# Exponentials and masked products in two pieces of 1024 columns instead of four of 512

### What does this kernel compute?

```python
# layer 0
Ws = 0.5 * (W + W.T); K = Ws * sigmoid(U @ U.T)
d = rsqrt(maximum(K.sum(-1), 1e-12)); x = x + w_scale * (K * d[:, None] * d[None, :]) @ h
# layer 1
h = inp @ W; lh = leaky_relu(h, 0.2)
e = (lh @ a[:64])[:, None] + (lh @ a[64:])[None, :]
dj = 0.8 * adj + 0.2 * e
attention = softmax(where(dj > 0, dj, -1e12), axis=1)
x = x + relu(attention @ h)
```

### What does the change do?

The exponentials of a tile and its masked products are done in two pieces of 1024 columns instead of four of 512. Each piece fills the whole of `exps`, so there is one buffer: an exponential waits for the masked product before it, and a masked product for the exponential before it. On VectorE a slot is now: logits of tile j, second half of tile j-1, total of tile j-1, gate products and other work, first half of tile j; its reciprocal comes at the head of the next slot. On ScalarE the second half of tile j-1 comes first in the slot, ahead of `weigh`. At the end of a batch the first gate products of the batch after next move between the two halves of tile 15, and all four `src_out` copies are made in slot 15. `WIDE` is 1024 and `WIDES` is 2; `part_sum` has two columns a tile.

```diff
@@ -490,27 +492,26 @@
                 dve.wait_ge(s_adjt[j % ADJT_SLOTS], 16 * (TILES // ADJT_SLOTS * b + j // ADJT_SLOTS + 1))
                 if j == 0:
                     dve.wait_ge(s_drained, work_base(b) + W_SRC + 4)
+                    if not (isinstance(b, int) and b == 0):
+                        dve.wait_ge(s_flag, b)
                 dve.sem_inc(s_begun, 1)
                 a = adjt[j % ADJT_SLOTS][:, :]
                 nc.vector.tensor_tensor_reduce(a, a, src_row[:, :], -0.8, 3.0e38, ALU.add, ALU.min,
                                                low[:, j:j + 1]).then_inc(s_t, 1)
 
-            def masked(b, j, chunks):
-
-                if j == 0 and 0 in chunks:
+            def masked(b, j, h):
+
+                if j == 0 and h == 0:
                     dve.wait_ge(s_drained, work_base(b) + W_DST + 2)
-                for q in chunks:
-                    dve.wait_ge(s_e, CHUNKS * (TILES * b + j) + q + 1)
-                    a = adjt[j % ADJT_SLOTS][:, q * CHUNK:(q + 1) * CHUNK]
-                    nc.vector.scalar_tensor_tensor(a, a, dst[:, j:j + 1], exps[:, (q % 2) * CHUNK:(q % 2 + 1) * CHUNK],
-                                                   ALU.is_lt, ALU.mult,
-                                                   part_sum[:, 4 * j + q:4 * j + q + 1]).then_inc(s_p, 1)
+                dve.wait_ge(s_e, WIDES * (TILES * b + j) + h + 1)
+                a = adjt[j % ADJT_SLOTS][:, h * WIDE:(h + 1) * WIDE]
+                nc.vector.scalar_tensor_tensor(a, a, dst[:, j:j + 1], exps[:, :], ALU.is_lt, ALU.mult,
+                                               part_sum[:, WIDES * j + h:WIDES * j + h + 1]).then_inc(s_p, 1)
 
             def total(b, j):
 
-
-                dve.wait_ge(s_p, CHUNKS * (TILES * b + j + 1))
-                nc.vector.tensor_scalar(summed[:, :], part_sum[:, 4 * j:4 * j + 4], 1.0, TINY, ALU.mult, ALU.add,
+                dve.wait_ge(s_p, WIDES * (TILES * b + j + 1))
+                nc.vector.tensor_scalar(summed[:, :], part_sum[:, WIDES * j:WIDES * (j + 1)], 1.0, TINY, ALU.mult, ALU.add,
                                         accum_out=total_sum[:, j:j + 1]).then_inc(s_z1, 1)
...
@@ -542,8 +543,8 @@
                     if l0 and j == J_CENTER:
                         dve.wait_ge(s_x1, b + 2)
                         mean(2 * (b + 1) + 1, x1_next)
-                    if j >= 2:
-                        masked(b, j - 1, (0, 1))
+                    masked(b, j - 1, 1)
+                    total(b, j - 1)
                     if l0 and j == TILES - 1:
                         leaky(b + 1)
                     if l0 and j == J_NORM:
@@ -552,26 +553,24 @@
                         make_k(b + 1, K_IN.get(rows[0], []))
                     if j == TILES - 1:
                         flags(b)
-                    masked(b, j - 1, (2, 3))
                     for r in rows[1:]:
                         make_k(b + 1, K_IN.get(r, []))
                     if more and j == J_NEXT:
                         dve.wait_ge(s_x, 16 * (b + 3))
                         mean(2 * (b + 2), x_in[:, :])
-                    total(b, j - 1)
+                    masked(b, j, 0)
                 invert(b, TILES - 2)
-                masked(b, TILES - 1, (0, 1))
+                if more:
+                    make_k(b + 2, [0])
                 if l0:
                     logits(b + 1, 0)
-                masked(b, TILES - 1, (2, 3))
+                masked(b, TILES - 1, 1)
                 total(b, TILES - 1)
                 invert(b, TILES - 1)
                 if more:
-                    make_k(b + 2, [0])
+                    make_k(b + 2, [1])
                 if l0:
-                    masked(b + 1, 0, (0, 1))
-                if more:
-                    make_k(b + 2, [1])
+                    masked(b + 1, 0, 0)
                 if more:
                     variance(2 * (b + 2))
...
-            def exponentials(b, j, chunks):
+            def exponentials(b, j, h):
 
                 act.wait_ge(s_t, TILES * b + j + 1)
-                for q in chunks:
-                    if j > 0 or q >= 2:
-
-                        act.wait_ge(s_p, CHUNKS * (TILES * b + j) + q - 1)
-                    nc.scalar.activation(exps[:, (q % 2) * CHUNK:(q % 2 + 1) * CHUNK],
-                                         adjt[j % ADJT_SLOTS][:, q * CHUNK:(q + 1) * CHUNK], ACT.Exp,
-                                         bias=low[:, j:j + 1], scale=-1.0).then_inc(s_e, 1)
+                if not (isinstance(b, int) and b == 0 and j == 0 and h == 0):
+                    act.wait_ge(s_p, WIDES * (TILES * b + j) + h)
+                nc.scalar.activation(exps[:, :], adjt[j % ADJT_SLOTS][:, h * WIDE:(h + 1) * WIDE], ACT.Exp,
+                                     bias=low[:, j:j + 1], scale=-1.0).then_inc(s_e, 1)
...
@@ -737,23 +733,22 @@
             def step(b, l0, more):
                 for j in range(1, TILES):
                     rows = ROWS_AT.get(j, []) if l0 else []
+                    exponentials(b, j - 1, 1)
                     if j >= 2:
                         weigh(b, j - 2)
                     if rows:
                         row_begin(b + 1, rows[0])
-                    if j >= 2:
-                        exponentials(b, j - 1, (2, 3))
+                    exponentials(b, j, 0)
                     if l0 and j == J_AGG:
                         agg_out(b + 1)
                     if l0 and j == J_TURN:
                         activ_t(b + 1)
                     if l0 and j == TILES - 1:
-                        src_out(b + 1, (0, 1))
+                        src_out(b + 1, range(4))
                     if rows:
                         row_end(b + 1, rows[0])
                     for r in rows[1:]:
                         row_begin(b + 1, r)
-                    exponentials(b, j, (0, 1))
                     for r in rows[1:]:
                         row_end(b + 1, r)
                     if l0 and j == J_CENTER:
@@ -762,18 +757,15 @@
                         hidden_t_out(b + 1)
                     if l0 and j == J_AGG:
                         agg_back(b + 1)
-                if l0:
-                    src_out(b + 1, (2, 3))
                 weigh(b, TILES - 2)
-                exponentials(b, TILES - 1, (2, 3))
+                exponentials(b, TILES - 1, 1)
                 weigh(b, TILES - 1)
                 if l0:
                     dst_out(b + 1)
                 if more:
                     square(2 * (b + 2))
                 if l0:
-                    exponentials(b + 1, 0, (0, 1))
-                    exponentials(b + 1, 0, (2, 3))
+                    exponentials(b + 1, 0, 0)
                     act.wait_ge(s_lsm, b + 1)
                     hidden_out(b + 1)
                 if more:
```

More of the change, by code:

```diff
@@ L29 @@
 HALF = ROW // 2
+WIDE = 2 * CHUNK
+WIDES = NODES // WIDE
 TINY = 1e-12
@@ L130, in gnn_program @@
         flag = sb("flag", TILES)
-        part_sum = sb("part_sum", TILES * 4)
+        part_sum = sb("part_sum", TILES * WIDES)
         total_sum = sb("total_sum", TILES)
         total_inv = sb("total_inv", TILES)
-        summed = sb("summed", CHUNKS)
+        summed = sb("summed", WIDES)
         lone_sum = sb("lone_sum", CH)
@@ L177, in gnn_program @@
         s_t = sem("logits_made")
-        s_e = sem("exp_chunks_made")
-        s_p = sem("masked_chunks_made")
+        s_e = sem("exp_halves_made")
+        s_p = sem("masked_halves_made")
         s_z1 = sem("totals_summed")
@@ L599, in _ @@
             variance(2)
-            masked(0, 0, (0, 1))
             make_k(1, [1])
+            masked(0, 0, 0)
             with dve.Fori(0, BATCH - 2) as b:
@@ L693, in dst_out @@
                 if not (isinstance(b, int) and b == 0):
-                    act.wait_ge(s_p, CHUNKS * TILES * b)
+                    act.wait_ge(s_p, WIDES * TILES * b)
                 for m in range(2):
@@ L804, in _ @@
             square(2)
-            exponentials(0, 0, (0, 1))
-            exponentials(0, 0, (2, 3))
+            exponentials(0, 0, 0)
             hidden_out(0)
```

### What does the profiler show before the change?

The page is one execution under the profiler, slowest core; times in us unless marked ns, Lnnn a source line. Parts: engine busy times, 40 slices in busy tenths (PEclk is TensorE's granted clock), DMA queues, the critical chain, the costliest instruction groups (busy, mean ns, idle before and its releaser), DMA issues. The chain is left out here.

```text
span 1287.3 us, 16602 instructions
## 1 busy us (share of the span) xinstructions
PE 874.8 (68%) x3888; PEld 371.5 (29%) x3888; DVE 1106.8 (86%) x2386; ACT 672.4 (52%) x1546; POOL 825.8 (64%) x454
## 2 busy tenths in 40 slices
PE   7792579465885578655795658856687468957554
PEld 3341234132331224212341323313243123413111
DVE  4624898998989899898989989898998999897994
ACT  5351357552674447553485536654376444855553
POOL 5959865678657766667656786577675877632002
PEclk9896799687995889877997879959898779969667
DMA  6857467755586556665567555866557746443550
GB/s 221 287 169 304 154 227 278 287 211 222 172 340 222 212 204 244 262 249 205 208 262 284 202 229 199 314 224 245 205 207 268 280 171 246 163 163 131 202 189 34
DMA packets 48647, 286.31 MB, mean 222 GB/s; under 512 B 5408, under 2 KB 7584, under 8 KB 21920
## 3 DMA queue, kind: packets, MB, share of 16 engines
q1 hardware_dynamic: 48560, 285.50, 60.1%
HBM read 281.28 MB, written 4.19 MB: 222 GB/s over the span
## 5 line engine op out<-in xcount | busy, mean ns | idle before, releaser
L707 ACT ACTIVATE exps<-adjt,low 128x512 f32<-128x512 f32 x512 | 337.8, 688 | 174.9 <-DVE adjt L505 174.7
L313 POOL TENSOR_TENSOR k_rows<-pair 128x1024 f32<-128x1024 f32 (+1 forms) x192 | 370.9, 1941 | 27.7 <-PE work L828 19.9
L924 PE MATMUL acc<-adjt,weighed 128*64 128x512 f32 x1024 | 302.2, 724 | 119.4 <-ACT weighed L718 119.2
L505 DVE SCALAR_TENSOR_TENSOR adjt<-adjt,dst,exps 128x512 f32<-128x512 f32 x512 | 361.6, 743 | 19.8 <-ACT exps L707 15.5
L495 DVE CUSTOM_DVE_ANT_0 adjt<-adjt,src_row 128x2048 f32<-128x2048 f32 x128 | 335.8, 2623 | 38.1 <-issue 23.0
L322 POOL TENSOR_TENSOR deg_inv<-deg,minus_half 128x1 f32<-128x1 f32 x128 | 189.7, 1483 | 169.1 <-DVE deg L470 169.0
L456 DVE CUSTOM_DVE_ANT_0 k_rows<-k_rows,gate 128x1024 f32<-128x1024 f32 (+1 forms) x192 | 260.5, 1380 | 29.6 <-POOL k_rows L313 24.8
L849 PE MATMUL acc<-k_rows,scaled 128*64 128x512 f32 (+3 forms) x640 | 184.2, 585 | 50.8 <-ACT scaled L633 50.8
L849 PE MATMUL acc<-left,scaled 128*64 128x512 f32 (+3 forms) x576 | 159.0, 540 | 39.6 <-ACT scaled L633 39.5
L623 ACT ACTIVATE left<-work 128x512 f32<-128x512 f32 (+3 forms) x288 | 147.6, 517 | 45.5 <-PE work L828 34.7
L828 PE MATMUL work<-cst,k_rows 128*128 128x128 f32 x960 | 147.4, 288 | 24.8 <-ACT left L623 11.1
(11 more groups left out here) (63 smaller groups left out, 815.9 us busy)
## 6 DMA issues: line engine op xcount, KB each, us to landing
adjt<-adj_t SPq DMA_DIRECT2D x128, 1024.0 KB, 5.1
pair<-adj_pairs SPq DMA_DIRECT2D x80, 1024.0 KB, 5.2
pair<-adj_pairs SPq DMA_DIRECT2D x16, 896.0 KB, 5.0
pair<-adj_pairs SPq DMA_DIRECT2D x16, 768.0 KB, 6.1
pair<-adj_pairs SPq DMA_DIRECT2D x16, 640.0 KB, 4.0
pair<-adj_pairs SPq DMA_DIRECT2D x16, 512.0 KB, 3.7
pair<-adj_pairs SPq DMA_DIRECT2D x16, 384.0 KB, 3.3
x_in<-x_rows SPq DMA_DIRECT2D x8, 512.0 KB, 6.5
```

The lines of the kernel that those rows point to most:

```text
L313: nc.gpsimd.tensor_tensor(k_rows[:, at:at + w], p[:, 0:w], p[:, w:2 * w], ALU.add).then_inc(s_sum, 1)
L505: nc.vector.scalar_tensor_tensor(a, a, dst[:, j:j + 1], exps[:, (q % 2) * CHUNK:(q % 2 + 1) * CHUNK], ALU.is_lt, ALU.mult, part_sum[:, 4 * ...
L707: nc.scalar.activation(exps[:, (q % 2) * CHUNK:(q % 2 + 1) * CHUNK], adjt[j % ADJT_SLOTS][:, q * CHUNK:(q + 1) * CHUNK], ACT.Exp, bias=low ...
L924: m = pe.matmul(chunk_of(acc1, q), weighed[j % 2][:, :], adjt[j % ADJT_SLOTS][:, q * CHUNK:(q + 1) * CHUNK], start=(j == 0), stop=False)
```

### What were the times without the change?

| | before |
|---|---|
| time, median of 3 runs | 1288.72 us (1288.13 to 1291.39) |
| span of the profiled execution | 1287.3 us |
| VectorE busy | 1106.8 us (86%) |
| GpSimd busy | 825.8 us (64%) |
| TensorE matmul busy | 874.8 us (68%) |
| ScalarE busy | 672.4 us (52%) |
| DMA | 286.31 MB, mean 222 GB/s |

### Did it help?

New time over old: 1.0176, so slower.

| | time, median | span profiled | VectorE busy | VectorE idle before the masked products |
|---|---|---|---|---|
| before | 1289.69 us (4 runs) | 1287.3 us | 1106.8 us | 19.8 us |
| after | 1313.45 us (4 runs) | 1311.3 us | 1030.3 us | 105.4 us |

The change made the kernel slower: the ratio is 1.0176, with a 95% interval of 1.0158 to 1.0193. VectorE is busy for 76.5 us less and the kernel takes 24 us more. Of the 76.5 us, 34.7 us are the masked products (361.6 us before, 326.9 after) and 14.0 us the gate products (260.5 and 246.5).

What follows compares the result with a forecast made beforehand. VectorE was taken to bound the kernel. Seven batches gain 2.6 us each, 18 us; the last loses 9; of the 9 us left, 2 come off for slots where another chain ends last: 1282 us, range 1267 to 1296.

Steps and rivals of the forecast that it cites:

- The batch's end loses some 1.5 us of waiting, since a gate product now fills it.: End of each of seven batches: a gain of 1.5 us of VectorE waiting, filled by a gate product.
- a bare slot becomes 6.2 us, 0.6 us more: Slots with nothing between the halves: from 5.61 to 6.2 us; charged 4 x 0.6 a batch, 15 x 0.6 in the last.
- a wide product takes 1.20 us from start to start, 0.27 us a tile less: Masked products on VectorE: 1.20 us wide, 0.14 us less than two narrow ones, a gain of 0.27 us a tile.
- the reciprocal 0.1 us less: Reciprocal on VectorE: no longer right behind the sum it waits for, a further gain of 0.1 us.
- nine slots of a batch keep this whole, 3.5 us: Slots with gate products, layer norm or leaky work between the halves keep the product and reciprocal gains: 3.5 us a batch.
- the last batch loses 9 us: Last batch, nearly all slots bare: 15 x 0.6 = 9 us lost to the exponential without a second buffer.
- The way to the other side that was named: Weighing behind an exponential delays TensorE and loads over 1 us; eight slots a batch, half a us each: 28 us, 1305 us.

### Why was the prediction wrong?

The forecast was 1282 us, about 7 us faster, with a range of 1267 to 1296; measured were 1313.45 us, 1.76% slower.

In what follows the seven batches are those that have layer 0 of the next batch beside them, and a slot is the time from one tile's logits pass to the next; slot 15 is a batch's last and ends with the first logits of the next batch. A bare slot is one in which VectorE has nothing to do between a tile's two halves. The leaky product is the leaky ReLU of the next batch's hidden rows, from which TensorE makes its source rows.

**The main cause is the new order of VectorE's and ScalarE's queues where one batch passes into the next.** The leaky product of the next batch, which starts the way to its source rows and first logits, was put on VectorE behind the second half of tile 14; and that half's exponential stands on ScalarE behind the copies that the leaky product itself waits for. A wide exponential and a wide masked product, 1.1 + 1.3 us, came into a chain that ended last there already (VectorE waited for its end, 0.2 to 1.0 us a batch, before too). Leaky started 2.47 us after the last copy in the mean of seven batches, where before it was 0.82 us. Moving the leaky product ahead of that masked product, and nothing else, took the kernel from 1313.45 to 1294.83 us. The second part is the exponential of tile 0's second half, moved from the end of one batch to the head of slot 1 of the next, behind copies that wait for GpSimd: VectorE waited 7.45 us for it in the last batch, and putting it back alone gave 1301.97 us. With both moves the kernel took 1277.07 us, below the 1292.11 us of the kernel before in the same comparison. The new order on narrow pieces and two buffers took 1306.14 us, against 1291.03 us before, so the order alone is 15 us; the wide pieces on one buffer added 7 us to it.

**"The batch's end loses some 1.5 us of waiting, since a gate product now fills it."** This is the step that failed. VectorE's waiting at the batch's end did not fall by 1.5 us, it rose from 1.6 to 5.4 us a batch, and slot 15 went from 12.59 to 16.32 us, 3.7 us longer. The forecast asked what would fill a wait there (1.39 us for an exponential of tile 15, in the third batch), not what the slot's other products wait for. That the copies of the hidden rows end just ahead of leaky could be read in the timeline of before, where leaky was idle 2.14 us for them in the seventh batch. With the order alone, on narrow pieces and two buffers, slot 15 took 16.11 us, so it is the order that did this and not the width. With leaky moved alone slot 15 took 13.49 us, so the place of leaky is 2.8 of the 3.7 us.

The traces split the 3.7 us as follows (means of the seven batches). The last copy of the hidden rows ended 0.83 us later after the slot's start (4.79 us, before 3.96): slots 13 and 14 became 2.0 us shorter for VectorE, and the chain to the hidden rows did not become as much shorter. Leaky started 1.65 us later after that copy. From leaky to the first logits it took 1.25 us more (9.06 us, before 7.81). The last part has to do with TensorE, which stood idle for 4.4 to 6.0 us while leaky was late (2.0 to 4.3 us before): the 64 source-row matmuls behind leaky took 920 ns each in the mean instead of 750, as more of them ran at 1.2 GHz instead of 2.4. With leaky moved alone they took 798 ns and the way to the logits 8.78 us. No run took away the last 0.9 us by itself.

**That a bare slot becomes 6.2 us, 0.6 us more, since the exponential between the halves has no second buffer.** The mechanism was right, the size a little high: 6.01 us in the last batch, and 1.7 us instead of 2.4 in slots 9 to 12 of the seven others. This is two opposite terms. The order alone made it 5.19 us from 5.61, as total and reciprocal moved into gaps; the wide pieces on one buffer then cost 0.82 us. Widening alone in the old order made it 6.43 us and the kernel 1315.85 us. So the single buffer is dear by itself (25 us in the old order) and much less so in the new one (1306.14 to 1313.45 us, 7 us): the reordering was needed for the width, and did its work in the bare slots.

A bare slot of the kernel after, timeline of VectorE with the exponential between:

```profile
1252.33 1.28 DVE L508 SCALAR_TENSOR_TENSOR adjt<-adjt,dst,exps 128x1024 f32<-128x1024 f32 x1
1253.65 0.15 DVE L514 TENSOR_SCALAR_CACHE_REDUCE summed<-part_sum 128x2 f32<-128x2 f32 x1
1253.71 1.12 ACT L704 ACTIVATE exps<-adjt,low 128x1024 f32<-128x1024 f32 x1 [2.09 <-DVE adjt L508]
1254.86 1.28 DVE L508 SCALAR_TENSOR_TENSOR adjt<-adjt,dst,exps 128x1024 f32<-128x1024 f32 x1 [1.05 <-ACT exps L704]
1256.07 0.16 DVE L519 RECIPROCAL total_inv<-total_sum 128x1 f32<-128x1 f32 x1
```

The hole is 1.05 us in every such tile. The Trainium skill, page "Perfetto Trace Analysis", section "Optimization Strategy", says that the same gap repeating on the engine that should be saturated can mean too few buffers for the next tile; here that agrees, with one buffer for the exponentials and 1.05 us a tile on the engine that sets the pace.

**That a wide product takes 1.20 us from start to start, 0.27 us a tile less, and the reciprocal 0.1 us less.** It was so: the reciprocal began 1.21 us after the product (1254.86 to 1256.07), and two narrow products took 0.67 us each. The masked products kept VectorE busy for 34.7 us less in all, 0.27 us a tile. In a bare slot the next logits pass began 0.07 us after the reciprocal, before 0.16 us. The Trainium skill, page "Perfetto Trace Analysis", section "Optimizing Scalar/DVE Operations", puts the access overhead of one VectorE instruction on PSUM at about 125 ns; the saving of 0.14 us for each instruction left out, of products that read the exponentials from PSUM, is near it.

**That nine slots of a batch keep this whole, 3.5 us, and that the last batch loses 9 us.** (Nine slots at 0.27 + 0.1 us are 3.3 us.) Slots 13 and 14, with layer norm work between the halves, gained 2.0 us together. Slots 1 to 8, where rows of layer 0 run beside, gained nothing in all: +2.3 in slot 1, -1.0 in the seven others. Slot 1 took on half a tile, 1.2 us of masked products, and most of what VectorE saved in the others came out as waiting: over slots 1 to 8 of the seven batches it waited 26.5 us for exponentials, where before it was 6.0 us, 4.5 us for GpSimd's sums (before none) and 14.3 us for ScalarE's row copies (before 18.5). So other work did not hide the exponential in all of these slots, as the forecast assumed: 8.7 us of the 26.5 lie in slot 1 and 17.7 in slots 7 and 8. The last batch lost 11.4 us: 0.4 us in each of eleven bare slots, and 7.7 us in slot 1, a wait that the sum didn't have.

**The way to the other side that was named** (rows weighed later, so loads later) did not happen: VectorE waited 0.9 us for tiles in all, against 2.9 us before. Its price didn't add up either: 28 us on top of 1282 us are 1310 us, not 1305. The kernel became slower, but by a chain that the prediction doesn't name.

Left open: the last 0.9 us of slot 15 (read from the traces, not removed by a run), why VectorE waits for exponentials in slots 7 and 8, and whether wide or narrow pieces are better once the seam is mended.

### What carries over to other kernels?

When instructions of an in-order queue change places, list for each one that moved what it waits for on the other engine's queue, and what stands ahead of that; a wait through two queues (leaky behind a product whose exponential is behind the copy that leaky needs) shows in neither queue alone. Do it at the seams first, where chains are short of filler, and not only in the steady slots: here the steady slots cost 0.4 us each and the seams 3.7 us. A reordering that pays in the steady state can be kept by moving the one or two instructions that sit on the seam's chain.

### What did the runs show of the hardware?

At the edge of the batch loop VectorE stands still with nothing to wait for that the profile shows. Timeline of the kernel after, the last instructions of the loop's body and the first of the next pass:

```profile
591.50 0.17 DVE L488 TENSOR_SCALAR ln_var<-ln_var 128x16 f32<-128x16 f32 x1
...
597.83 3.47 DVE L499 CUSTOM_DVE_ANT_0 adjt<-adjt,src_row 128x2048 f32<-128x2048 f32 x1 [6.16 <-issue]
```

The idle time was 4.4 to 4.7 us in the kernel before and 6.0 to 6.2 us in the kernel after, five times each, and 0.17 us or none where the next batch begins outside the loop. With leaky moved ahead, which changes the order and not the number of instructions, it was 4.5 to 6.2 us. The Trainium skill, page "Runtime: NRT & Kernel Launch", section "Instruction fetch mechanics", says that a taken branch to a target outside the current window of instructions forces a fetch before execution goes on; the trace agrees in that the hole is there only at the loop's edge. Why its length differs was not tested.

The gate products, whose operands all lie outside PSUM, take a time that depends on what GpSimd does meanwhile. One of 128 x 1024 took 1.20 to 1.23 us with GpSimd idle and up to 3.36 us beside it. The one of 128 x 896 at the seam took 1.33 us in the kernel before, beside GpSimd's last sum, of 64 columns; moved by the change to where GpSimd works on 1024 and 512 columns of `hidden`, it took 2.78 us. Timeline of VectorE and GpSimd, kernel before and after:

```profile
590.46 1.33 DVE L456 CUSTOM_DVE_ANT_0 k_rows<-k_rows,gate 128x896 f32<-128x896 f32 x1
590.91 1.05 POOL L367 TENSOR_TENSOR lone_sum<-hidden 128x64 f32<-128x64 f32 x1
```

```profile
585.74 2.43 POOL L362 TENSOR_TENSOR hidden<-hidden,flag 128x1024 f32<-128x1024 f32 x1 [8.85 <-ACT weighed L714]
...
586.34 2.78 DVE L458 CUSTOM_DVE_ANT_0 k_rows<-k_rows,gate 128x896 f32<-128x896 f32 x1
```

Over the kernel the gate products became cheaper, not dearer (260.5 us before, 246.5 us after), but a reordering moves such operations in and out of GpSimd's way, and a sum that takes one duration for them misses it. The leaky product, also without an operand in PSUM, took 1.22 us in the kernel after where GpSimd was idle and up to 2.72 us beside it. The masked products of the kernel after, which read `exps` from PSUM, kept to 1266 to 1282 ns throughout.
